# Value blocks of a fused convolution and channel-attention kernel get a second staging buffer each

**Trace summary.** How to read it: one execution, slowest core, us unless ns; L and a number is a source line. 1 busy time by engine, 2 the same in 40 slices (tenths; PEclk the granted TensorE clock), 3 DMA queues, 4 the chain that set the end, 5 groups by cost and what they waited for, 6 DMA issues and landing times. The chain is left out here.

```text
span 6580.9 us, 224675 instructions
## 1 busy us (share of the span) xinstructions
PE 5770.6 (88%) x87058; PEld 4843.9 (74%) x87058; DVE 3797.0 (58%) x7960; ACT 2935.6 (45%) x6260; POOL 1667.5 (25%) x1682
## 2 busy tenths in 40 slices
PE   1898889988998899888998899889988899977787
PEld 0787778777886778777877788677877787867777
DVE  6555565556555655556555665565555654555665
ACT  0443344334443444334433444344433443457777
POOL 7002520054004500252005400450025201631111
PEclk9999999999999999999999999999999999989998
DMA  6785679666885688567966698568856795569998
GB/s 149 198 217 159 178 191 217 172 173 180 214 212 148 174 206 216 160 182 187 217 176 173 183 220 205 160 169 208 221 155 183 194 218 144 157 194 296 296 303 262
DMA packets 1067181, 1294.28 MB, mean 197 GB/s; under 512 B 109616, under 2 KB 875776, under 8 KB 1036032
## 3 DMA queue, kind: packets, MB, share of 16 engines
q1 hardware_dynamic: 1041152, 1187.92, 67.8%
q0 software_dynamic: 25600, 100.67, 5.3%
HBM read 774.16 MB, written 514.22 MB: 196 GB/s over the span
## 5 line engine op out<-in xcount | busy, mean ns | idle before, releaser
L804 PE MATMUL bank<-bands,space 128*128 128x96 f16 x57024 | 2632.2, 208 | 244.7 <-DVE rows_sp L1135 182.4
L804 PEld LDWEIGHTS bank<-bands,space 128*128 128x128 f16 x57024 | 2544.2, 99 | 353.5 <-DVE rows_sp L1135 202.7
L1116 DVE TENSOR_TENSOR space<-bank,space 128x512 f16<-128x512 f32 (+1 forms) x1280 | 881.1, 689 | 1323.9 <-ACT space L649 1323.2
L649 ACT ACTIVATE space<-bank 128x512 f16<-128x512 f32 (+1 forms) x1280 | 767.7, 600 | 1579.2 <-DMA yv_scratch<-space 756.1
L1130 DVE TENSOR_TENSOR rows_sp<-bank,rows_sp 128x384 f16<-128x384 f32 x1056 | 572.5, 556 | 699.5 <-ACT rows_sp L665 687.5
L665 ACT ACTIVATE rows_sp<-bank 128x384 f16<-128x384 f32 x1056 | 511.1, 491 | 993.4 <-PE bank L804 989.3
L794 PE MATMUL bank<-xa_hi,w 128*128 (+3 forms) x2560 | 774.7, 384 | 62.2 <-issue 29.9
L602 POOL MEMSET space<- 128x384 f32 x8 | 3.3, 418 | 3119.9 <-DVE m L1199 3119.9
L794 PE MATMUL bank<-xb,w 128*128 (+3 forms) x2560 | 766.2, 381 | 0.0
L593 POOL TENSOR_TENSOR sq<-space 128x384 f32<-128x384 f32 x512 | 423.6, 827 | 1059.8 <-ACT space L683 1012.6
L1476 ACT ACTIVATE mixed_out<-bank,shift,t_sd 128x128 f32<-128x128 f32 x1536 | 556.0, 475 | 176.9 <-PE bank L1458 115.5
(11 more groups left out here) (149 smaller groups left out, 8029.7 us busy)
## 6 DMA issues: line engine op xcount, KB each, us to landing
space<-y_scratch SPq DMA_DIRECT2D x176, 1560.0 KB, 7.6
y_scratch<-space SPq DMA_DIRECT2D x768, 260.0 KB, 8.7
space<-yv_scratch SPq DMA_DIRECT2D x176, 780.0 KB, 4.5
stage<-in_x SPq DMA_DIRECT2D x480, 256.0 KB, 4.7
zin<-z_scratch SPq DMA_DIRECT2D x64, 1536.0 KB, 7.7
out<-mixed_out POOLq DMA_DIRECT2D x64, 1536.0 KB, 9.0
z_scratch<-space SPq DMA_DIRECT2D x168, 576.0 KB, 5.0
stage<-in_x SPq DMA_DIRECT2D x736, 128.0 KB, 5.0
```

Of the source, the lines that this page charges most:

```text
L649: nc.scalar.activation(ystage[0:m, t, :, 0, 1:1 + W], rows(bank[0:m, :]), ACT.Copy).then_inc(y_hi, 1)
L804: last = nc.tensor.matmul(bank[:, i * BAND:(i + 1) * BAND], tile[:, g_in + i, y_low, dx:dx + W], bands[:, w_low, g_band + i, dx, :], start ...
L1116: nc.vector.tensor_tensor(ystage[0:m, t, :, 1, 1:1 + W], rows(bank[0:m, :]), ystage[0:m, t, :, 0, 1:1 + W], ALU.subtract).then_inc(y_split, 1)
```

**Starting point.**

- median of 3 runs: 6570.9 us (6563.69 to 6587.17)
- the profiled execution, its own time: 6582.62 us
- its span in the profile: 6580.9 us
- TensorE busy, mean granted clock: 5770.6 us (88%), 0.963
- VectorE, ScalarE, GpSimd busy: 58%, 45%, 25%
- DMA, mean over the span: 197 GB/s
- ScalarE line 649, idle before it for the stores of `yv_scratch`: 756.1 us
- image 3, for example: query/key stage, value stage: 2330.95 to 2694.83, then to 3041.90 us
- layer 1: from about 5833 us to the end

**Task.**

```python
# layer 0, heads = 4, 48 channels each
qkv = einsum('bchw,oc->bohw', groupnorm(x), w_qkv)        # 192 -> 576 channels
qkv = depthwise_conv3x3(qkv, w_dw, padding='SAME')
q, k, v = split(qkv, 3)                                   # 192 channels each
attn = softmax(l2norm(q) @ l2norm(k).T * temperature)     # per head 48 x 48, over 16384 pixels
x = x + einsum('bchw,oc->bohw', attn @ v, w_proj)
# layer 1: a wrapped 1 x 128 depthwise filter along the width, plus bias
x = x + wide_filter(groupnorm(x)) + bias
```

**Change tried.**

- `ystage` keeps its five buffers. Value units of even quads use buffers 3 and 4 as before; those of odd quads use buffers 0 and 1, which are idle in the value stage. Each of the four has its own count, `yv_stored[block][odd]`.
- Odd value quads need buffers 0 and 1 free of the last query and key stores (a new ScalarE wait in turn 9), and the query and key units of the next image need them free of value stores (a new ScalarE wait at the start of `v_late`). `select` and `wpt` are loaded over the same memory, so SyncE waits for the value stores of quads 0 to 5 before it issues them, and GpSimd clears the borders of buffers 0 and 1 again after the attention step.
- Statistics run one quad further ahead: six quads are gathered at the end of the query/key stage. They close in tile (8, 1), with its one value unit (`v_stats`), instead of in tile (9, 0). The four late tiles then make one query/key quad each, quads 0 to 3.
- `gram_edge(True)` moves behind the second slot of the first turn.
- TensorE's value loop is written out for two turns a pass instead of one. The scratch column `colbs[1]` moves from byte 12480 to 16640.

```diff
-EARLY_Q, EARLY_V, EARLY_S = 4, 6, 5
+EARLY_Q, EARLY_V = 4, 6
...
+        def q_unit(n, t, bank):
+            return n, t, bank, t, y_stored[t], n
+
+        def v_unit(n, t, bank, odd, pairs):
+            return n, t, bank, t - NQ if odd else t, yv_stored[t - NQ][odd], pairs
...
         def ahead_units(it, s):
-            made = {(MAIN, 0): (), (MAIN, 1): (0,), (MAIN + 1, 0): (1,), (MAIN + 1, 1): (2, 3)}[it, s]
-            return [(n, t, V_SET[(t + 1) % 3]) for n in made for t in range(NQ)]
+            n = (it - MAIN) * 2 + s
+            return [q_unit(n, t, V_SET[(t + 1) % 3]) for t in range(NQ)]
...
             def y_high(b, slot):
-                for n, t, bank in slot:
+                for n, t, bank, buf, stored, done in slot:
                     m = BLOCKS[t][1] - BLOCKS[t][0]
-                    act.wait_ge(y_stored[t], 16 + (b * LOADS + n) * 16)
+                    act.wait_ge(stored, 16 + (b * (LOADS if t < NQ else LOADS // 2) + done) * 16)
...
                 q_turn(b, (5, 0), True, ahead)
+                values_stored(b, EARLY_V // 2, EARLY_V // 2)
                 sp.wait_ge(gram_closed, b + 1)
                 sp.dma_start(select.rearrange("p h i m -> p (h i m)"), select_in).then_inc(attn_loaded, 16)
...
+                if late and it == MAIN:
+                    for t in range(NV):
+                        act.wait_ge(y_stored[t], 16 + (b + 1) * LOADS * 16)
+                        settled(act)
                 step(b, q_slot(it, 2, late), b, q_norm(u, 2, late))
...
+            def v_late(b, u, ahead):
+                it = turn(u)
+                if ahead and it == MAIN:
+                    act.wait_ge(borders, 4 * (b + 1) + 2)
+                    settled(act)
+                    for t in range(NV):
+                        act.wait_ge(yv_stored[t][1], 16 + (b + 1) * (LOADS // 2) * 16)
+                        settled(act)
...
                 pointwise(b, q_slot(it, 1, late))
+                if opening:
+                    pe.wait_ge(y_split, 3 + unit(b, EARLY_Q, 0))
+                    settled(pe)
+                    gram_edge(True)
                 gram_tile(b, it, 0, TOUT)
...
                 pe.wait_ge(z_split, PAIRS_T + b * (H // 2))
-                pe.wait_ge(y_split, 3 + unit(b, EARLY_Q, 0))
                 settled(pe)
-                gram_edge(True)
```

More of the change, by code:

```diff
@@ L566, in _ @@
             pool.wait_ge(table_stored, 32)
-            clear_borders(NB)
+            clear_borders(0, NB)
             n = 0
@@ new lines, in v_main @@
+                last = ahead and isinstance(it, int) and it == MAIN - 1
+                values(b, it, 0, first)
+                if first:
+                    act.wait_ge(borders, 4 * (b + 1))
+                    settled(act)
+                y_high(b, v_units(u, 0))
+                if last:
+                    value_high(b, it, 1, 0)
+                    z_pair(b, *before(it, 1), 0)
+                    value_high(b, it, 1, 1)
+                    root(b * 2 + 2, GROUPS + 2)
+                    z_pair(b, *before(it, 1), 1)
+                    value_high(b, it, 1, 2)
+                    z_pair(b, *before(it, 1), 2)
+                else:
+                    values(b, it, 1)
@@ new lines, in v_main, with v_late @@
+                y_high(b, v_units(u, 1))
+                if last:
+                    normalise_hi(b + 1, quad((0, 0), 0))
+            def v_late(b, u, ahead):
+                it = turn(u)
+                if ahead and it == MAIN:
+                    act.wait_ge(borders, 4 * (b + 1) + 2)
+                    settled(act)
+                    for t in range(NV):
+                        act.wait_ge(yv_stored[t][1], 16 + (b + 1) * (LOADS // 2) * 16)
+                        settled(act)
+                for s in range(2):
+                    values(b, it, s)
+                    units = ahead_units(it, s) if ahead else []
+                    step(b + 1, units[0:2], b + 1, quad((0, 0), (it - MAIN) * 2 + s + 1) if ahead else None)
+                    if it == ITERS - 1 and s:
+                        z_pair(b, it, s, 0)
+                    y_high(b + 1, units[2:])
@@ L783, in pointwise @@
             def pointwise(b, slot):
-                for n, t, bank in slot:
+                for n, t, bank, _, _, _ in slot:
                     c0, c1 = BLOCKS[t]
@@ L1013, in _ @@
             for n in range(EARLY_Q):
-                pointwise(0, [(n, t, V_SET[t]) for t in range(NQ)])
+                pointwise(0, [q_unit(n, t, V_SET[(t + 1) % 3]) for t in range(NQ)])
             pe.wait_ge(bands_made, 1)
@@ L1309, in image, with v_late @@
+            def v_late(b, u, ahead):
+                it = turn(u)
+                for s in range(2):
+                    v_tile(b, it, s, b + 1, ahead_units(it, s) if ahead else [], (),
+                           quad((0, 0), (it - MAIN) * 2 + s + 1) if ahead else None, False, it == ITERS - 1 and s == 1)
             def image(b, first, ahead):
```

304 lines of the change are left out of this document (141 added, 163 removed).

**Effect.** Change in run time: -3.2%.

The changed kernel takes 6362.1 us (median of 4 runs, 6360.3 to 6368.9) against 6568.5 us of the kernel before beside it (4 runs, 6563.7 to 6587.2): ratio 0.9683, 95% interval 0.9662 to 0.9703. The gain is 206 us; forecast were 254, 6317 us. It went down almost where it was meant to, and part of it was given back in a stretch on which the forecast had spent no term.

The account below looks back on a forecast made before the run. TensorE, busy 88% of the span, was held to idle mainly by taps waiting on late value stores. Terms 196 + 5 + 15 + 38 = 254 us off 6570.9 gave 6317 us, bounds 6256 to 6468, 0.8 within 6285 to 6390.

Parts of the forecast that it names:

- Main tiles, images 0 to 6: Value stage: second buffer ends the store wait, tiles go from 14.40 to 12.65 us, 196 us (123 to 225).
- 0, or up to some 0.7 us for each pass if code arrives late, 20 us in all: TensorE's longer value loop: costed at nothing, with 20 us of late code only in the bad case.
- there the wait is all there is to win: Main tiles: granted clock is 1.00, so only removed waiting could gain, not faster matmuls.
- Attention: Start of attention, eight times: own buffer brings line 898 forward by 1.9 us, 15 us in all (0 to 16).
- `select` stayed hidden: Attention: SyncE's new wait delays this load, landing near 2705 against a need at 2708.5, so no cost.
- Last five tiles: Late tiles and image start, seven times: 5.5 us each, 38 us (0 to 54); statistics tile 17.3 us.
- Costed at nothing: the start of an image: Image start: moved gram_edge costs nothing; about 5 us waiting for the load replaces 9.7 us for VectorE.
- The clock: Image start: throttled matmuls after the wait stay, put at nothing; 14 us over seven images in the upper case only.
- The rival on `z_out`'s store: Main tiles: late landing of this single-buffered store costs 0.45 us a tile, giving 6370 us; chance 0.20.
- The rival that the statistics bind: Main tiles: statistics, not the store, hold them near 14.2 us; only 80 us won, 6491 us; chance 0.05.
- the slower one: Main tiles: z_out store landing beyond 9.3 us makes the kernel slower, 6650 us at 10 us; chance 0.03.
- Layer 1: Grouped with the start and image 7's last tiles: forecast change of 0 us.

Follow-up runs that it names:

- e1: Changed kernel with both quads of a value block sharing one staging buffer again, the rest kept: 6606.6 us, ratio 1.0232 to the kernel before.
- e3: Changed kernel with TensorE's value loop back to one turn per pass: 6293.7 us, ratio 0.9676 to the kernel before.
- e6: Changed kernel with one-turn value loop, image loop written out and normalise_scale later in the statistics tile: 6226.4 us, ratio 0.9642 to the kernel before.
- e7: Changed kernel with one-turn value loop and normalise_scale later in the statistics tile, image loop kept: 6252.2 us, ratio 0.9677 to the kernel before.
- e5: Changed kernel with VectorE's normalise_scale moved behind the last low part in the tile closing the statistics: 6281.5 us, ratio 0.9732 to the kernel before.
- e4: Changed kernel with TensorE's loop over images 1 to 6 written out: 6320.9 us, ratio 0.9719 to the kernel before.
- e4b: Kernel before with TensorE's loop over images 1 to 6 written out: 6462.3 us, ratio 1.0002 to the unaltered kernel before.
- e2: Changed kernel with the zeroing of the Gram banks back at the image's start: 6317.5 us, ratio 0.9710 to the kernel before.

**Why the prediction was right and wrong.**

The forecast 6317 us lies 45 us under the 6362 measured. The mechanism of its largest term held; one stretch that it had costed at nothing did not. By its steps:

- *Main tiles, images 0 to 6: 196 us forecast; (1817.49 - 204.23) - (1622.82 - 199.81) = 190 measured.* e1 shows that it was the buffer. The tile without a stall is 12.49 us, not the 12.65 taken; at that size the term is 214 us, and e3, e6 and e7, all at 1599 us, show it attainable. So the 190 are near the 196 by luck: the floor was better than taken, and something else took the difference. The changed kernel is 24 us above those 1599 here, 18 of them in images 3 and 6. Of the 24, 8.7 us are the stalls of the doubled loop, 9.4 are waits for VectorE, and the rest is slower matmuls. It is 33 and 25 us above in its other two profiles, 17.7 and 13.9 us of it such stalls. "0, or up to some 0.7 us for each pass if code arrives late, 20 us in all" had named this cost and taken nothing for it, and no row gave the 0.7; its size in all was fair for the main tiles, but it falls as 4 to 5 us in a few passes, with the slow clock behind it, and a second part of it falls at the image starts. Nor was "there the wait is all there is to win": the clock is 1.00 in the rows of images 3 and 7, but 0.99 in the other six, and 35 of the 195 us came as shorter busy time. The sum had them all the same, since it was made from whole tiles.
- *Attention: 15 us forecast, 13.3 measured.* Line 898 (now 935) was to come 1.9 us earlier:

```profile
2593.95 0.86 PE L859 MATMUL bank<-rows_sp 128*96 128x192 f16 x8
2594.64 0.50 PE L868 MATMUL bank<-zeros 128*96 128x128 f16 x6
2597.72 0.75 PE L935 MATMUL bank<-ident,space 96*96 96x96 f32 x4 [2.58 <-DVE space L1201]
```

  In image 3 it comes 3.77 us behind line 859, where the earlier trace rows had 5.77: 2.0 us. `select` stayed hidden.
- *Last five tiles: 38 us forecast, 28.2 measured.* Two sizes were off. The tile that closes the statistics takes 19.2 us, not 17.3:

```profile
2839.04 0.59 PE L913 MATMUL bank<-grp_a,space 128*128 128x192 f32 x2 [1.17 <-DVE space L1121]
2849.61 0.51 PE L887 MATMUL bank<-ident,rows_sp 128*128 128x128 f16 x6 [1.72 <-DVE rows_sp L1183]
2853.33 0.82 PE L887 MATMUL bank<-ident,rows_sp 128*128 128x128 f16 x6 [3.21 <-DVE rows_sp L1187]
```

  The first two of these three waits were, before:

```profile
2973.91 0.59 PE L876 MATMUL bank<-grp_a,space 128*128 128x192 f32 x2 [0.40 <-DVE space L1073]
2983.55 0.51 PE L850 MATMUL bank<-ident,rows_sp 128*128 128x128 f16 x6 [1.99 <-DVE rows_sp L1135]
```

  The forecast saw the third grow (2.46 in the earlier trace rows, now 3.21), with a low part in front of it. It did not see that the closing of the statistics is pushed back as well, from 0.40 to 1.17. Together the waits grew by 1.25 us. The other 1.2 us it had left out altogether: they are the unit's own matmuls, TensorE's busy time in this tile going from 11.90 us to 13.10. e5 shows what the third wait hangs on. And the first load of the next image, issued 11.4 us into the tile (12.2 forecast), landed in 10.1 us for image 3 (8.7 forecast; that of image 4 before had taken 10.7, which the earlier trace rows, a median of all such loads, hid), so the tile is 20.2 to 22.6 us against 20.9.
- *Costed at nothing: the start of an image.* This step failed: 28.7 us slower here, 33.2 on the other chip. The forecast moved `gram_edge`, took away the 9.7 us wait, put 5 us of waiting for the load in its place, and asked only the clock what that would leave. In that wait two packets of TensorE's code for the next image had also been arriving, as the DMA view of before shows. And it priced the longer value loop for its own passes only, not for what it does to the image loop around it. e4 writes the image loop out and wins 25 us of the stretch; e7 keeps it, shortens the value loop, and wins 18.6; e6 does both and is 27 us below the changed kernel of the other chip. e4b shows that the kernel before, with its cover and its short loop, paid nothing; e2 that the moved zeroing is not the cause. How the 33 us divide between the lost cover and the longer loop no run shows, as none has the doubled loop under the old cover. The clock, put at nothing too, is a part: 8.0 of the 33.2 us are the same matmuls taking longer.
- *The rival on `z_out`'s store* had its premise right: ScalarE's waits for it grew from 38.5 us (15) to 122.4 (67), and DMA's share in the main tiles rose to 0.74. By the Trainium skill, "DMA: Bandwidth & Descriptors", Latency and other measured facts, the forecast estimated this landing up to 1.8 us longer under load. The trace shows far less, 5.2 us in the median instead of 5.0. TensorE pays where one lands late, as here (ACT, then PE):

```profile
2681.52 0.49 ACT L705 ACTIVATE space<-bank 128x384 f16<-128x384 f32 x1 [2.82 <-DMA z_scratch<-space]
```

```profile
2686.92 0.51 PE L887 MATMUL bank<-ident,rows_sp 128*128 128x128 f16 x6 [1.25 <-DVE rows_sp L1183]
```

  That is 2.0 us in the 16 tiles of image 3, at most 9.4 us in all, and nothing in e3 and e7: the cover that the forecast worked out (7.1 us of landing) was enough nearly everywhere. The rival that the statistics bind, and the slower one, did not come.
- *Layer 1*, forecast unchanged, was 749.2 us after 755.7. It took 737 to 757 us in the other profiles, so that is no gain of the change.

The Trainium skill, "Runtime: NRT & Kernel Launch", Instruction fetch mechanics, says that code comes in blocks of 16 KiB, that their arrival is mostly hidden, and that a taken branch to code that is not at hand makes the engine wait for its fetch. The trace agrees with the size (5.60 MB in 342 packets) and with the branch: in the profile after, all seven stalls of over 2 us before taps stand where a loop of TensorE has just turned back, at the first tap of a pass of the value loop (4.25 us in the row above) or nine taps into an image (images 2 to 6 alone). It agrees with "mostly hidden" away from these places, where no such wait is above 1.4 us. The turn back of a value loop of two tiles, 2 x 189 matmuls and as many weight loads, showed no stall in any run; that of four did.

**What to carry to other kernels.**

When a wait is taken away, ask what else was finishing inside it: here the engine's own code, which no wait of the profile names until it is the last to come. A stall marked issue at the same place of each pass, together with more packets on the instruction queue, is read as a loop whose code does not stay; look whether such a packet ends just before the engine goes on, and shorten the loop before blaming the schedule. A longer inner loop can also make the turn back of the loop around it dearer. And an edit whose time does not move (e4) may be a gain and a loss of 25 and 33 us; sum the stretches of the trace before it is dropped, since beside the short loop the same edit came with 23 us less (e6 against e7, on two chips).

**What was not expected of the hardware.**

- TensorE's loop of two tiles a pass ran without a stall, that of four, in the unaltered changed kernel, stalled for 4.2 to 5.1 us in some passes of some images, not the same images in each execution (3 and 6; 3 and 4; 5 and 6). What picks them is open. Writing out the image loop moved the stalls to images 4 to 7.
- After such a stall the 36 taps behind it run at the low clock level, 3.06 us instead of 1.70. Of the 8 us that image 3's main tiles are longer than those of its neighbours, 4.25 are the stall, 2.4 longer busy time (202.35 us against 199.95), and most of the rest the waits behind late stores of z.
- The same kernel before took 6568, 6503, 6460 and 6460 us in four settings, 1.7% apart, and its main tiles, where it waits for stores, make up 53 of the 116 us between the two times that were profiled. The spread of a stretch in which TensorE never stops (199.81 us in image 7 of the changed kernel) is nil. The changed kernel spreads by 0.9%.
